# Moving eight-matmul filler groups, and one layer-norm step, within a software-pipelined attention block

## The chip, the cores and the metric

The kernel runs on one core of one Trainium2 chip. Its engines each run their own instruction queue in order: TensorE (PE; its weight loads are listed as PEld), VectorE (DVE), ScalarE (ACT), GpSimd (POOL) and SyncE (SP), which issues most DMAs. The metric is the device time of one execution in microseconds (us), lower is better.

## The reference

One block of a transformer with adaptive layer norm, over `x` of shape (8, 1024, 256), 16 heads of 16 channels:

```python
mod = (_silu(L0_c) @ L0_wmod).reshape(L0_c.shape[0], 6, 1, -1)
sa, ca, ga, sb, cb, gb = (mod[:, 0], mod[:, 1], mod[:, 2], mod[:, 3], mod[:, 4], mod[:, 5])
h = _layernorm(x, axis=-1) * (1 + ca) + sa
x = x + ga * _L0_attn_ref(h, ...)      # causal softmax attention, then w_out and b_out
h = _layernorm(x, axis=-1) * (1 + cb) + sb
x = x + gb * _L0_ffn_ref(h, ...)       # two mixes of h with the token before it:
                                       # sigmoid(xr W_r) * (relu(xk W_k)^2 W_v)
```

`ga` and `gb` are kept at least 0.25 away from zero. Everything is float32; the matmuls of projections are done as three products of high and low parts.

## The kernel before, in words

The program walks the 8 batches one after the other. A batch has four stages `s` = 0 to 3 (four heads each, and in the feed-forward part 256 of the 1024 tokens each), and a stage has 12 ticks `t` = 0 to 11. I write (s,t) for a tick. In every tick each engine has its own short list of work, written out by hand in the order in which it stands in the code, and the engines meet through semaphores. Four strands are interleaved:

- **Row strand**, for the next stage: TensorE makes scores by rows into four banks `row_ps` (`row_pair`, L1287), VectorE takes their maxima (`maximum`, L1044 with the causal mask, L1048 without). A bank is written again only when the maxima of the unit four places back are done (`row_bank`). Each tick has up to four units, two "early" and two "late".
- **Column strand**, for this stage: TensorE makes transposed scores into two banks `col_ps` (`score_columns`, L1246), ScalarE takes the exponentials into `weights` (L823), on diagonal blocks GpSimd zeroes the masked triangle (`select`, L669, two instructions for a tick, in ticks 0 to 3 and 8 to 11), and one tick later TensorE multiplies with the values into `val_ps` (`values`, L1309).
- **Front strand**, for the next batch: in stage 0 VectorE takes statistics of the batch's eight token tiles in four steps (`layernorm_stats`, L1082 and L1086, at the ticks STATS_STEPS), GpSimd turns them into 1/sqrt(var) and a shift in two steps (`rstd`, L655 to L660, four instructions each, at RSTD_STEPS), ScalarE normalises in stage 1, ticks 2 and 3 (NORM_STEPS, L867).
- **Back strand**, for the batch before: for each 256 tokens the output projection (step u=2), the second norm, and the feed-forward products `recept` (u=10), `key` (u=11), `value` (u=13). TensorE does each with high parts first (L1347, L1362) and then with low parts (L1353, L1368), for which GpSimd makes the low parts just before: `o_lo` (L703, u=2), `mix_lo` (L725, two instructions, u=10), `k_lo` (L729, u=13). At u=3 VectorE adds the projection to the residual (L1131).

`keep_load` (L1261) is filler: eight matmuls of 512 columns, two at a time on the two halves of the array, whose result is overwritten by the next column scores. They stand at (1,4), (2,3), (3,3) and (3,4) of every batch. Batch 0 has no back strand yet; the last batch has no next batch, so no front strand, and no row strand in its stage 3. After batch 7 a tail finishes its feed-forward part.

In GpSimd's body, the order inside a tick is: low parts and other work of the front and back strands, then `select`, then `rstd`, then the finishing adds (L741 to L751).

Of the kernel before, what the change touches and what calls it, by code (L numbers as in the profile page):

```python
# [66 lines left out]
COL_FIRST = [sum(len(n) for n in COL_HEADS[:t]) for t in range(STEPS + 1)]  # L67
# [20 lines left out]
assert sum(PER_STEP) == UNITS  # L88


LOAD_AT_ROWS, LOAD_AT_COLUMNS, LOADS = ((2, 3), (3, 3)), ((1, 4), (3, 4)), 4

SPLIT_STEP, STATS_STEPS, NORM_STEPS = 5, (5, 7, 8, 9), (2, 2, 3, 3)
RSTD_STEPS = ((0, 8), (0, 11))

V_EARLY, V_STEPS, QK_STEPS, T_STEPS = (7, 9), (0, 3), (4, 5, 7, 8), (3, 5, 7, 9)

# [12 lines left out]
def build(nc, x, w_in_t, w_out_t, b_out, w_r_t, w_k_t, w_v_t, mu_r, mu_k, c_t, wmod, out):  # L110
# [8 lines left out]
    with ExitStack() as ctx:  # L119
# [6 lines left out]
        def sem(name):  # L126
            return ctx.enter_context(nc.semaphore(name))
# [116 lines left out]
        exp_done = sem("exp_done")  # L244
# [75 lines left out]
        def attends(kind):  # L320
            return kind in ("start", "second", "mid", "last")

        def fronts(kind):
            return kind in ("first", "start", "second", "mid")
# [4 lines left out]
        def has_rows(kind, s):  # L329
            return fronts(kind) if s == G - 1 else attends(kind)  # L330

        def has_late(kind, s):

            return backs(kind) if s == 0 else attends(kind)
# [33 lines left out]
        def exp_index(b, s, c):  # L368

            return b * (COLS * G) + (COLS * s + c)  # L370

        def bank_of(position, period, banks):

            if position >= banks:
                return position % banks, banks
            last = max(p for p in range(period) if p % banks == position)
            return position, position + period - last
# [40 lines left out]
        def dense_units(b, kind):  # L418

            units = []  # L420
            for s, t, at in timeline(b, kind):
                f = front_unit(b, kind, s, t)
                if f:
                    units.append((s, t, f[0], f[2]))
                for item in at:
                    u = back_unit(*item)
                    if u and item[0] < B:
                        units.append((s, t, *u))
            return units
# [3 lines left out]
        def row_groups(t):  # L433

            first = sum(PER_STEP[:t])
            units = list(range(first, first + PER_STEP[t]))
            return units[:2], units[2:]
# [180 lines left out]
        def _(pool):  # L618
# [43 lines left out]
            def select(b, s, t):  # L662

                c0, c1 = COL_FIRST[t], COL_FIRST[t + 1]
                for part in range(2):
                    wait_apart(pool, "pool", exp_done, exp_index(b, s, c0 + (c1 - c0) // 2 * (part + 1)))
                    heads = slice(2 * part, 2 * part + 2) if c1 - c0 == 4 else slice(part, G, 2)
                    w = weights[:, t % 2, heads, 0:P]
                    nc.gpsimd.affine_select(out=w, in_=w, compare_op=ALU.is_ge, fill=0.0, base=0,  # L669
                                            pattern=[[0, 2], [1, P]], channel_multiplier=-1).then_inc(sel_done, 1)  # L670
# [82 lines left out]
            def body(b, kind):  # L753
                for s, t, at in timeline(b, kind):
# [5 lines left out]
                    if attends(kind) and t in DIAGONAL:  # L760
                        select(b, s, t)
                    if (s, t) in RSTD_STEPS and fronts(kind) and attends(kind):
                        half = RSTD_STEPS.index((s, t))
                        tiles = slice(4 * half, 4 * half + 4)
# [445 lines left out]
        def _(pe):  # L1210
# [17 lines left out]
            def stack_at(stack, rows, head, n0, n1):  # L1228

                half = n0 // HALF  # L1230
                return stack[rows, half, head // 2, n0 - HALF * half:n1 - HALF * half]
# [18 lines left out]
                        if i == len(heads) - 1:  # L1250
                            last.then_inc(cols_ready, 1)

            def keep_load(b, s, t, after):

                for n in range(LOADS):
                    for odd in range(2):
                        bank, ago = bank_of(COLS * s + COL_FIRST[t] + odd, COLS * G, COL_BANKS)
                        if n == 0:
                            pe.wait_ge(exp_done, exp_index(b, s, COL_FIRST[t + after] + odd) + (1 - ago))
                        rows = slice(ROW_TILE * odd, ROW_TILE * odd + MAX_AT)  # L1260
                        nc.tensor.matmul(col_ps[bank][:], stack_at(k_stack[s % 2], rows, odd, 0, P),  # L1261
                                         stack_at(q_stack[s % 2], rows, odd, 0, HALF), start=True, stop=True,
                                         skip_group_check=True)
# [181 lines left out]
            def row_scores(b, s, units):  # L1445

                for u in units[::2]:
                    row_pair(b, s, u)

            def body(b, kind):  # L1450
                dense = dense_units(b, kind)
                before = [None]
                if kind not in ("first", "start"):
                    before = [dense_units(b - 1, BEFORE[kind])[-1]]

                def claim_dense():

                    if before[0]:
                        pe.wait_ge(free[before[0][2]], before[0][3])
                    before[0] = dense.pop(0)  # L1460

                for s, t, at in timeline(b, kind):
                    cols = range(COL_FIRST[t], COL_FIRST[t + 1], 2) if attends(kind) else ()
                    early, late = row_groups(t) if has_rows(kind, s) else ([], [])

                    last = (b, s, t - 1) if t else (b - 1, G - 1, STEPS - 1) if s == 0 else (b, s - 1, STEPS - 1)
                    unit = front_unit(b, kind, s, t)

                    row_scores(b, s, early)
                    if (s, t) in LOAD_AT_COLUMNS and attends(kind):  # L1470
                        keep_load(b, s, t, 0)
                    for c in cols[:1]:
                        score_columns(b, s, t, c)
                    if attends(kind) if t else has_late(kind, s):
                        values(*last)
                    dense_step = unit or any(back_unit(*item) for item in at)
                    if dense_step:
                        row_scores(b, s, late)
                    for c in cols[1:]:
                        score_columns(b, s, t, c)  # L1480
                    if (s, t) in LOAD_AT_ROWS and attends(kind):
                        keep_load(b, s, t, 1)
                    if not dense_step:
                        row_scores(b, s, late)
                    if unit:
                        claim_dense()
                        front(unit)
                    for item in at:
                        if back_unit(*item):
                            if item[0] < B:  # L1490
                                claim_dense()
                            back(*item)

            open_first()
            pipeline(nc.tensor, body)


# [27 lines left out]
```

## Time and profile before

| | us |
|---|---|
| three runs | 1452.61, 1457.23, 1455.2 (median 1455.2) |
| the profiled execution's own time | 1452.61 |
| its span in the trace | 1450.9 |
| PE busy | 1323.6 (91%) |
| DVE busy | 1153.6 (80%) |
| ACT busy | 958.4 (66%) |
| POOL busy | 668.9 (46%) |

What the table means: some 1.7 us of the profiled time lie outside the span. A batch takes 167.4 us in the steady part (the filler of tick (2,3) stands at 482.84, 650.22 and 817.64). No engine is busy all the time; the program is a chain that goes back and forth between the engines, with TensorE on it for most of the time.

### The profile page before, as it was taken

The page shows a single profiled execution, that of the slowest core. Times are in us where ns is not written, and L with a number is a line of the kernel's source. Part 1 is how long each engine was busy: PE and PEld are TensorE (multiplying, and loading weights), DVE is VectorE, ACT ScalarE, POOL GpSimd, SP SyncE. Part 2 cuts the span into 40 slices and gives each one's busy share as a digit, 9 for nine tenths or more (in the row PEclk, how much of TensorE's full clock was granted, in tenths as well). Part 3 has the DMA queues.
Part 4 walks back from the last instruction along what each step waited for, and adds up shares of the span by engine and source line. Part 5 has one row for each costly group of instructions (what it writes and reads, how often), then busy time and mean ns, then how long its engine had stood idle before and what let it go on. Part 6 is the DMA issues. An engine that isn't in the chain of part 4 may idle for free.

```text
span 1450.9 us, 28255 instructions
## 1 busy us (share of the span) xinstructions
PE 1323.6 (91%) x9000; PEld 751.0 (52%) x9000; DVE 1153.6 (80%) x3627; ACT 958.4 (66%) x1916; POOL 668.9 (46%) x1042
## 2 busy tenths in 40 slices
PE   5799999999999999999999999999999999999855
PEld 5344444555555556555554556545555555544454
DVE  7879878987798888887889777987789877888244
ACT  2067656866777766777668666786767667667643
POOL 4023122654545354653545455554546545344554
PEclk9599989999999999999999999999999999999978
DMA  4322224222322224222232124322232223321110
GB/s 144 58 67 55 55 58 114 53 68 71 104 70 57 63 65 119 68 57 67 74 100 62 52 74 104 84 51 55 72 112 65 67 64 85 91 60 50 39 31 30
DMA packets 84133, 102.84 MB, mean 71 GB/s; under 512 B 20736, under 2 KB 49672, under 8 KB 83984
## 3 DMA queue, kind: packets, MB, share of 16 engines
q1 hardware_dynamic: 83408, 100.24, 26.1%
q8 instruction: 72, 1.18, 0.4%
q10 hardware_dynamic: 576, 0.79, 0.3%
q14 instruction: 77, 0.63, 0.2%
HBM read 31.74 MB, written 8.94 MB: 28 GB/s over the span
## 4 chain that ended last, share of the span: by engine, by line
PE 64%; ACT 12%; issue 6%; DVE 6%; POOL 5%; SPq 3%; DMA 3%; ACTq 0%; POOLq 0%; DVEq 0%
PE val_ps L1309 15%; PE col_ps L1246 14%; PE row_ps L1287 11%; ACT weights L823 8%; PE dense_ps L1347 5%; PE dense_ps L1319 4%; POOL weights L669 3%; PE dense_ps L1320 3%; PE dense_ps L1321 3%; SPq L498 2%; PE dense_ps L1353 2%; PE col_ps L1261 2%; PE dense_ps L1362 2%; PE dense_ps L1338 1%; ACT xn_c L867 1%
## 5 line engine op out<-in xcount | busy, mean ns | idle before, releaser
L823 ACT ACTIVATE weights<-col_ps 128x512 f32<-128x512 f32 (+2 forms) x1280 | 643.8, 556 | 267.3 <-PE col_ps L1246 251.4
L1044 DVE CUSTOM_DVE_ANT_0 row_ps<-row_ps,row_mask 128x128 f32<-128x128 f32 (+3 forms) x1024 | 476.6, 518 | 142.4 <-PE row_ps L1287 139.7
L669 POOL TENSOR_SCALAR_AFFINE_SELECT weights<-weights 128x256 f32<-128x256 f32 x512 | 213.7, 427 | 473.4 <-ACT weights L823 469.5
L1246 PE MATMUL col_ps<-q_stack,k_stack 64*128 64x512 f32 (+3 forms) x1536 | 394.2, 391 | 24.8 <-ACT weights L823 20.8
L1048 DVE TENSOR_REDUCE max_parts<-row_ps 128x1 f32<-128x512 f32 x512 | 329.4, 682 | 48.8 <-PE row_ps L1287 47.4
L1309 PE MATMUL val_ps<-weights,v_ones 128*32 128x512 f32 (+3 forms) x3072 | 329.8, 501 | 14.9 <-POOL weights L669 5.9
L1287 PE MATMUL row_ps<-k_stack,q_stack 62*128 62x512 f32 (+3 forms) x1536 | 328.5, 416 | 14.8 <-ACT v_ones L809 7.5
L1246 PEld LDWEIGHTS col_ps<-q_stack,k_stack 64*128 64x128 f32 x1536 | 206.2, 187 | 206.9 <-ACT weights L823 189.0
L1287 PEld LDWEIGHTS row_ps<-k_stack,q_stack 62*128 62x128 f32 x1536 | 160.4, 189 | 208.9 <-DVE max_parts L1044 71.7
L1044 DVE DVE_READ_ACCUMULATOR2_ANT max_parts<- 128x1 f32 x1024 | 145.3, 142 | 0.0
L1309 PEld LDWEIGHTS val_ps<-weights,v_ones 128*32 128x32 f32 x3072 | 61.4, 108 | 101.9 <-issue 59.9
L725 POOL TENSOR_TENSOR mix_lo<-mixed,mix_hi 128x512 fp32r<-128x512 f32 x64 | 81.6, 1295 | 17.1 <-ACT mix_hi L916 14.4
L718 POOL TENSOR_TENSOR h_diff<-h 128x512 f32<-128x512 f32 x32 | 33.3, 1040 | 109.5 <-ACT h L887 109.3
L1148 DVE SCALAR_TENSOR_TENSOR mixed<-h_diff,mus,h 128x256 f32<-128x256 f32 x128 | 63.5, 537 | 10.2 <-POOL h_diff L718 10.2
L1319 PE MATMUL dense_ps<-h_hi,w_hi 128*128 128x512 f32 x124 | 55.5, 448 | 3.0 <-POOL h_lo L644 3.0
L1076 DVE STREAM_TRANSPOSE max_rows<-max_parts 32x32 f32<-32x32 f32 x256 | 51.3, 200 | 4.9
L729 POOL TENSOR_TENSOR k_lo<-k_sq,k_hi 128x512 fp32r<-128x512 f32 x28 | 39.7, 1419 | 25.6 <-ACT k_hi L921 25.6
L1321 PE MATMUL dense_ps<-h_hi,w_lo 128*128 128x512 f32 x124 | 49.2, 396 | 0.0
L1320 PE MATMUL dense_ps<-h_lo,w_hi 128*128 128x512 f32 x124 | 49.1, 396 | 0.0
L679 POOL TENSOR_TENSOR h_lo<-h_full,h_hi 128x512 fp32r<-128x512 f32 x28 | 35.8, 1280 | 26.8 <-DVE h_full L1108 26.8
L897 ACT ACTIVATE h_diff<-dense_ps 128x512 f32<-128x512 f32 x28 | 16.7, 598 | 47.6 <-PE dense_ps L1368 47.6
L655 POOL TENSOR_SCALAR shift_c<-mv_c 128x2 f32<-128x2 f32 x32 | 8.6, 268 | 82.1 <-DVE mv_c L1086 81.7
(196 smaller groups left out, 1933.3 us busy)
## 6 DMA issues: line engine op xcount, KB each, us to landing
q_stack<-q_part SPq DMA_DIRECT2D x384, 64.0 KB, 2.2
k_stack<-k_part SPq DMA_DIRECT2D x372, 64.0 KB, 2.2
xa<-in_x SPq DMA_DIRECT2D x9, 1024.0 KB, 6.2
att<-val_out SPq DMA_DIRECT2D x64, 128.0 KB
recips<-recip_rows SPq DMA_DIRECT2D x32, 256.0 KB
xq<-in_x SPq DMA_DIRECT2D x28, 256.0 KB, 3.2
out<-xq SPq DMA_DIRECT2D x28, 256.0 KB, 2.1
q_stack<-max_rows SPq DMA_DIRECT2D x128, 8.0 KB
```

The costliest lines, as they stand in the source:

```text
L669: nc.gpsimd.affine_select(out=w, in_=w, compare_op=ALU.is_ge, fill=0.0, base=0, pattern=[[0, 2], [1, P]], channel_multiplier=-1).then_inc( ...
L725: nc.gpsimd.tensor_tensor(mix_lo[:, m], mixed[:, m], mix_hi[:, m].bitcast(F32), ALU.subtract).then_inc(mix_lo_done, 1)
L823: nc.scalar.activation(weights[:, t % 2, heads[0]:heads[-1] + 1:2, 0:q1 - q0], col_ps[bank][:, 0:n * (q1 - q0)].rearrange("p (h q) -> p h ...
L1044: last = nc.vector.tensor_tensor_reduce(out=scores, in0=scores, in1=row_mask[:, HALF - width:HALF], scale=1.0, scalar=MASKED, op0=ALU.add, ...
L1048: last = nc.vector.reduce_max(dest, bank[:, 0:len(heads) * width].rearrange("p (h k) -> p h k", h=len(heads)), AX_X)
L1246: last = nc.tensor.matmul(col_ps[bank][:, i * (q1 - q0):(i + 1) * (q1 - q0)], stack_at(k_stack[s % 2], rows, heads[i], P * j, P * (j + 1)) ...
L1287: last = nc.tensor.matmul(banks[odd][:, n * width:(n + 1) * width], stack_at(q_stack[stack], rows, heads[n], P * i, P * (i + 1)), stack_at ...
L1309: last = nc.tensor.matmul(val_ps[32 * h:32 * h + 32, q0 - base:q1 - base], v_ones[:, j, G * s + h].rearrange("p d a -> p (d a)"), weights[ ...
L1319: nc.tensor.matmul(dst, a_hi(c), b_hi(c), start=(c == 0), stop=False)
L1320: nc.tensor.matmul(dst, a_hi(c), b_lo(c), start=False, stop=False)
L1321: last = nc.tensor.matmul(dst, a_lo(c), b_hi(c), start=False, stop=(c == KC - 1))
L1347: nc.tensor.matmul(dense[:, i, :], a_hi[:, c, P * i:P * (i + 1)], w(part, at, D)(c), start=(part is w_hi and i == 0 and c == 0), stop=Fals ...
```

## The change

Three tables of numbers and one place in TensorE's list change.

1. The filler of ticks (2,3) and (3,3) stood in TensorE's list after the tick's column scores and values, and waited for the exponentials of the same tick. It now stands at the very start of the tick, ahead of the early row scores, and waits for the exponentials of the tick before. The fillers at (1,4) and (3,4) stay.
2. The fourth statistics step of VectorE goes from (0,9) to (0,11).
3. GpSimd's two `rstd` steps go from (0,8) and (0,11) to (0,9) and (1,0).

```diff
-LOAD_AT_ROWS, LOAD_AT_COLUMNS, LOADS = ((2, 3), (3, 3)), ((1, 4), (3, 4)), 4
+LOAD_AT_START, LOAD_AT_COLUMNS, LOADS = ((2, 3), (3, 3)), ((1, 4), (3, 4)), 4
-SPLIT_STEP, STATS_STEPS, NORM_STEPS = 5, (5, 7, 8, 9), (2, 2, 3, 3)
-RSTD_STEPS = ((0, 8), (0, 11))
+SPLIT_STEP, STATS_STEPS, NORM_STEPS = 5, (5, 7, 8, 11), (2, 2, 3, 3)
+RSTD_STEPS = ((0, 9), (1, 0))
...
-            def keep_load(b, s, t, after):
+            def keep_load(b, s, t):
...
-                            pe.wait_ge(exp_done, exp_index(b, s, COL_FIRST[t + after] + odd) + (1 - ago))
+                            pe.wait_ge(exp_done, exp_index(b, s, COL_FIRST[t] + odd) + (1 - ago))
...
+                    if (s, t) in LOAD_AT_START and attends(kind):
+                        keep_load(b, s, t)
                     row_scores(b, s, early)
                     if (s, t) in LOAD_AT_COLUMNS and attends(kind):
-                        keep_load(b, s, t, 0)
+                        keep_load(b, s, t)
...
-                    if (s, t) in LOAD_AT_ROWS and attends(kind):
-                        keep_load(b, s, t, 1)
```

**GpSimd, stage 0 from tick 8 to tick (1,1), batch 1 (the same in batches 2 to 6).** Before, word for word as the built program has it; `shift_a`, `var_a`, `rstd_a` are the `rstd` step, `weights` the selects:

```order
L669 AFFINE_SELECT weights<-weights 128x2x128 x2
L655 TENSOR_SCALAR shift_a<-mv_a 128x4
L656 TENSOR_SCALAR var_a<-mv_a 128x4
L658 TENSOR_TENSOR rstd_a<-var_a,neg_half 128x4
L660 TENSOR_TENSOR shift_a<-shift_a,rstd_a 128x4
L669 AFFINE_SELECT weights<-weights 128x2x128 x2
L725 TENSOR_TENSOR mix_lo<-mixed,mix_hi 128x512 x2
L669 AFFINE_SELECT weights<-weights 128x2x128 x4
L655 TENSOR_SCALAR shift_a<-mv_a 128x4
```

and now:

```order
L669 AFFINE_SELECT weights<-weights 128x2x128 x4
L655 TENSOR_SCALAR shift_a<-mv_a 128x4
L656 TENSOR_SCALAR var_a<-mv_a 128x4
L658 TENSOR_TENSOR rstd_a<-var_a,neg_half 128x4
L660 TENSOR_TENSOR shift_a<-shift_a,rstd_a 128x4
L725 TENSOR_TENSOR mix_lo<-mixed,mix_hi 128x512 x2
L669 AFFINE_SELECT weights<-weights 128x2x128 x6
L655 TENSOR_SCALAR shift_a<-mv_a 128x4
L656 TENSOR_SCALAR var_a<-mv_a 128x4
L658 TENSOR_TENSOR rstd_a<-var_a,neg_half 128x4
L660 TENSOR_TENSOR shift_a<-shift_a,rstd_a 128x4
L729 TENSOR_TENSOR k_lo<-k_sq,k_hi 128x512
```

The first `rstd` step stood between the selects of ticks 8 and 9 and now stands between the selects of tick 9 and `mix_lo` of tick 10; the second stood before the selects of (1,0) and now stands between them and `k_lo` of (1,1).

**TensorE, from the end of tick (2,2) to tick (2,4).** Before:

```order
L1353 MATMUL dense_ps<-w_hi,o_lo 128x256 x4
L1287 MATMUL row_ps<-k_stack,q_stack 128x512 x2
L1246 MATMUL col_ps<-q_stack,k_stack 128x128 x4
L1309 MATMUL val_ps<-weights,v_ones 32x256 x4
L1261 MATMUL col_ps<-q_stack,k_stack 128x512 x8
L1287 MATMUL row_ps<-k_stack,q_stack 128x512 x2
L1287 MATMUL row_ps<-k_stack,q_stack 128x128 x4
L1246 MATMUL col_ps<-q_stack,k_stack 128x512 x2
```

and now:

```order
L1353 MATMUL dense_ps<-w_hi,o_lo 128x256 x4
L1261 MATMUL col_ps<-q_stack,k_stack 128x512 x8
L1287 MATMUL row_ps<-k_stack,q_stack 128x512 x2
L1246 MATMUL col_ps<-q_stack,k_stack 128x128 x4
L1309 MATMUL val_ps<-weights,v_ones 32x256 x4
L1287 MATMUL row_ps<-k_stack,q_stack 128x512 x2
L1287 MATMUL row_ps<-k_stack,q_stack 128x128 x4
L1246 MATMUL col_ps<-q_stack,k_stack 128x512 x2
```

The eight fillers (L1261) moved ahead of the tick's early row scores, column scores and values; nothing else moved.

## Rows read from the trace of the kernel before

**Rows 1.** The page, parts 1 and 2: busy us, share, count; 40 slices.

```profile
PE 1323.6 (91%) x9000; PEld 751.0 (52%) x9000; DVE 1153.6 (80%) x3627; ACT 958.4 (66%) x1916; POOL 668.9 (46%) x1042
PEclk9599989999999999999999999999999999999978
```

**Rows 2.** Windows: stretch, its us, busy us (count) by engine, PEclk, DMA share, GB/s.

```profile
191.00:1347.00 1156.00, 1097.60 (x7692) 616.51 (x7684) 959.66 (x3067) 816.15 (x1641) 563.90 (x884) 1.00 0.28 73
180.00:191.00 11.00, 10.52 (x56) 4.81 (x60) 8.33 (x38) 5.75 (x13) 2.44 (x6) 0.61 0.35 86
```

**Rows 3.** Chain that ended last, ticks (0,10) and (0,11), batch 3: start, us, what.

```profile
591.32 0.90 POOL mix_lo L725
...
593.80 0.79 POOL weights L669 x2
594.59 0.04 issue
594.63 0.64 PE val_ps L1309 x8
```

**Rows 4.** Timeline, stage 0, batch 3: start us, us, what [idle before <-releaser].

```profile
587.69 0.25 POOL L655 TENSOR_SCALAR shift_a<-mv_a 128x4 f32<-128x4 f32 x1
...
589.59 0.20 POOL L660 TENSOR_TENSOR shift_a<-shift_a,rstd_a 128x4 f32<-128x4 f32 x1
589.73 0.41 POOL L669 TENSOR_SCALAR_AFFINE_SELECT weights<-weights 128x256 f32<-128x256 f32 x1
...
590.82 0.41 POOL L669 TENSOR_SCALAR_AFFINE_SELECT weights<-weights 128x256 f32<-128x256 f32 x1 [0.68 <-ACT weights L823]
...
591.32 2.53 POOL L725 TENSOR_TENSOR mix_lo<-mixed,mix_hi 128x512 fp32r<-128x512 f32 x2
...
592.02 0.74 DVE L1082 BATCH_NORM_STATS2 stats_a<-xa 128x6 f32<-128x256 f32 x2
...
592.91 0.25 DVE L1086 BATCH_NORM_AGGREGATE mv_a<-stats_a 128x2 f32<-128x6 f32 x2
...
593.12 0.64 PE L1353 MATMUL dense_ps<-w_hi,mix_lo 128*128 128x256 f32 x4
...
594.63 0.64 PE L1309 MATMUL val_ps<-weights,v_ones 128*32 128x256 f32 x8 [0.28 <-POOL weights L669]
```

**Rows 5.** The same timeline, ticks (1,0) and (1,1).

```profile
599.37 0.43 DVE L1044 CUSTOM_DVE_ANT_0 row_ps<-row_ps,row_mask 128x256 f32<-128x256 f32 x1 [0.95 <-PE row_ps L1287]
...
600.00 0.41 POOL L669 TENSOR_SCALAR_AFFINE_SELECT weights<-weights 128x256 f32<-128x256 f32 x1 [0.77 <-ACT weights L823]
...
600.86 1.22 DVE L1163 TENSOR_TENSOR att_n<-att,recips 128x1024 f32<-128x1024 f32 x1
...
601.44 1.79 POOL L729 TENSOR_TENSOR k_lo<-k_sq,k_hi 128x512 fp32r<-128x512 f32 x1 [1.03 <-ACT k_hi L921]
...
603.60 0.64 PE L1353 MATMUL dense_ps<-w_hi,k_lo 128*128 128x256 f32 x4
```

**Rows 6.** Timeline of batch 3, tick (2,3): the `k_lo` before it, then the tick.

```profile
642.83 1.27 POOL L729 TENSOR_TENSOR k_lo<-k_sq,k_hi 128x512 fp32r<-128x512 f32 x1 [1.03 <-ACT k_hi L921]
...
649.05 0.50 PE L1287 MATMUL row_ps<-k_stack,q_stack 62*128 62x512 f32 x2
...
649.58 0.69 DVE L1048 TENSOR_REDUCE max_parts<-row_ps 128x1 f32<-128x512 f32 x1 [0.23 <-PE row_ps L1287]
...
650.22 1.44 PE L1261 MATMUL col_ps<-q_stack,k_stack 62*128 62x512 f32 x8
...
650.78 0.69 DVE L1048 TENSOR_REDUCE max_parts<-row_ps 128x1 f32<-128x512 f32 x1
...
651.69 0.44 PE L1246 MATMUL col_ps<-q_stack,k_stack 64*128 64x512 f32 x1
...
651.73 0.33 PE L1287 MATMUL row_ps<-k_stack,q_stack 62*128 62x128 f32 x2
```

**Rows 7.** Timeline of the last batch, ticks (3,3) and (3,4): both filler groups in one row.

```profile
1356.42 2.35 PE L1261 MATMUL col_ps<-q_stack,k_stack 62*128 62x512 f32 x16
...
1358.39 0.61 PE L1246 MATMUL col_ps<-q_stack,k_stack 64*128 64x512 f32 x2
```

**Rows 8.** Timeline of batch 0: ticks (0,9) to (0,11), then (2,3).

```profile
105.86 0.41 POOL L669 TENSOR_SCALAR_AFFINE_SELECT weights<-weights 128x256 f32<-128x256 f32 x1 [0.66 <-ACT weights L823]
...
107.79 0.41 POOL L669 TENSOR_SCALAR_AFFINE_SELECT weights<-weights 128x256 f32<-128x256 f32 x1 [0.44 <-issue]
...
108.25 0.64 PE L1309 MATMUL val_ps<-weights,v_ones 128*32 128x256 f32 x8 [0.47 <-POOL weights L669]
...
152.45 0.50 PE L1287 MATMUL row_ps<-k_stack,q_stack 62*128 62x512 f32 x2 [0.43 <-DMA k_stack<-k_part]
```

## The prediction

> **What bounds the kernel now.** I read the page first, for the shares: TensorE is busy 91% of the span, VectorE 80%, ScalarE 66%, GpSimd 46% [rows 1]. TensorE is not at its peak in that time, so I went on to the windows: from 191 to 1347 us the granted clock is full (2.4 GHz) and TensorE has 1097.6 of 1156 us busy [rows 2]. The program has fixed lists for each engine, so a share says little; what counts is which engine is late at each meeting. The chain that ended last tells that. In most ticks it runs through TensorE, but in ticks (0,10) and (0,11) it runs through GpSimd: `mix_lo`, then the two selects, and then the `values` matmuls start 0.04 us after the selects [rows 3]. So GpSimd, with only 46% busy, has no slack at that place, and the change puts work just ahead of it. Then I read the timeline of one middle batch around each moved piece. Batches 1 to 6 have both the next batch's norm and the feed-forward part, and repeat this pattern.
>
> **The first `rstd` step, (0,8) to (0,9).** Before, it ran from 587.69, and the select behind it began at 589.73 [rows 4]: it holds GpSimd's queue for 2.04 us. There it cost nothing on the path, since the second select of tick 9 (590.82) waited another 0.68 us for exponentials. Now it stands behind that select and ahead of `mix_lo`. That select cannot start earlier, so everything behind it on GpSimd comes 2.04 us later: `mix_lo` at 593.36 instead of 591.32, its first half (2.53/2 = 1.27 us) done at 594.63, the selects of tick 10 done at 596.62 instead of 594.58 (593.80 + 0.79 = 594.59 in [rows 3]). TensorE needs the first half at 593.12 and would get it at about 594.68 (1.56 us wait), and then the selects at 594.63, where it already waited 0.28 us for them [rows 4]; it gets them at 596.67. The two waits are not added: the later one holds, 2.04 us. What is behind TensorE in its queue are the `key` product, the row and column scores of (1,0), and so the exponentials and maxima; all come later together, and I see no other engine with work stored up that would win the time back. In batches 1 to 6: 6 x 2.04 = 12.2 us. Below that the bound is what later waits of TensorE on things that do not move would absorb (none are seen, so I allow half, 6 us).
>
> In batch 0 there is no `mix_lo`, but the selects of tick 10 come behind the step: the second select of tick 9 ends at 105.86 + 0.41 = 106.27, plus 0.08, 2.04 and two selects of 0.41 gives 109.2, against 108.20 now (107.79 + 0.41), and the `values` at 108.25 already waited on them [rows 8]. 1.0 us.
>
> **The second `rstd` step, (0,11) to (1,0).** It leaves a place where it delayed nobody and now starts behind the second select of (1,0), which ends at 600.41 [rows 5], both on the old clock of that batch. It runs to 602.55; `k_lo` of (1,1), which now starts at 601.44, follows. With 1.27 us, what `k_lo` takes elsewhere [rows 6], it ends at 603.82, and TensorE's L1353 at 603.60 starts 0.05 later, 603.87: 0.3 us. With the 1.79 us that it takes in this place it would end at 604.34, 0.8 us. I take 0.3, since the 1.79 us stood beside VectorE's `att_n` product (600.86 to 602.08) [rows 5], and the new place is behind it. 6 x 0.3 = 1.8 us, bounds 0 and 4.8. The Trainium skill ("GPSIMD Engine Reference", its table of properties) says that GpSimd's SBUF interfaces are shared with VectorE and contend with VectorE instructions that have two SBUF inputs. `att_n` has two, so by that rule too the 1.27 us are right, and the rows of 1.79 against 1.27 us agree; without the rule the sum would be 3 us more. ScalarE needs the two steps only in (1,2) and (1,3), more than 5 us later: free.
>
> **The statistics step on VectorE, (0,9) to (0,11).** It takes 592.02 to 593.16, 1.14 us [rows 4]. In its new place VectorE would start the maxima of (1,0) 1.1 us later, and it has an idle gap of 0.95 us right behind those four maxima, at 599.37, for which it waits on TensorE [rows 5]. So it costs at most 0.2 us, and nothing since TensorE is itself 2 us late by then. At its old place nobody waits for VectorE: the TensorE rows there name GpSimd [rows 4]. 0 us, bounds -1 and +1 us in all seven batches.
>
> **The filler of (2,3) and (3,3).** Eight fillers take (1358.39 - 1356.42)/2 = 0.98 us of TensorE [rows 7], before and after. The question is what is behind them. Before, TensorE was at 649.05 with the early row scores, VectorE started on them at 649.58, then the residual add, then the second maximum (650.78 to 651.47), and the next tick's row scores, which need that bank, started at 651.73, with the column scores at 651.69 and later beside them [rows 6]. In between TensorE had column scores, values, the filler (650.22) and the late row scores. So two paths of the same length, 2.6 us, run side by side from 649.05: TensorE's own work with the filler in it, and VectorE's chain. The filler was nearly hidden in VectorE's chain. Now it stands ahead of the fork. VectorE starts 0.98 us later, TensorE then has 0.98 us less to do in the meantime and waits for VectorE. The slack was 0.1 us (651.73 - 651.47 = 0.26 us, of which I take 0.16 for the handing over). So 0.88 us a place; I take 0.85, as some of VectorE's chain behind is not tight. Bounds: 0 (the fork is elsewhere) and 0.98. The places are (2,3) and (3,3) of batches 1 to 6 and (2,3) of batch 7: 13 x 0.85 = 11.0 us. Three more are milder. In batch 0 the filler can run in a wait of 0.43 us for a DMA [rows 8], and there is no residual add in VectorE's chain: 0.4 us for each of two. In batch 7 (3,3) has no row scores, and filler simply changes place with equal work: 0.2 us. Together 12.0 us.
>
> **The sum** against the profiled execution's own time, 1452.6: 12.2 + 1.0 + 1.8 + 0 + 12.0 = 27.0, so 1479.6 us. That execution was the fastest of three; the median is 1455.2, 2.6 us above.
>
> **The rivals.**
> - *Only one of the two large terms is on the path.* GpSimd's alone gives 1452.6 + 15.0 = 1467.6; the filler's alone 1452.6 + 12.0 = 1464.6. For it speaks that the chain in the (2,3) tick is read as all TensorE; against it that the times of both paths agree within 0.1 us.
> - *The clock falls in places.* In the steady part it never fell. Before 191 it fell once, in a thin stretch between two batches: 180 to 191 at a mean of 0.61 [rows 2], so 11 x 0.39 = 4.3 us of full-speed clock lost. The change leaves TensorE waiting 1.6 and 0.5 us in (0,10) and (0,11), and in (2,3) and (3,3) it moves filler out of the middle of a thin stretch. If that brings one such fall in half of the six batches, 3 x 4.3 = 13 us more, 1492.5. The Trainium skill ("TensorE: Matmul & The Clock Gate", What's actually happening) states that "the default state is throttled, and activity releases the throttle"; it speaks against thinning out TensorE's work, and the steady part's full clock neither confirms nor denies it.
> - *Faster.* If VectorE's chain is not what holds the row scores of tick 4, the filler at the start delays nothing, and the late row scores, the maxima on VectorE and the column scores of tick 4 no longer have it directly ahead of them: up to 0.98 us is won at 13 places, 12.7 us. It would have to be joined by a free ride of `rstd` on GpSimd. 1452.6 - 12.7 = 1439.9. This decides when the row scores of (2,4) have more than 0.98 us of slack against VectorE; the rows show 0.1.
> - *No change*: both steps are absorbed within their batch, 1452 to 1456.
>
> **How the numbers follow.** Forecast, both terms, 0.62. One term alone 0.16. Clock falls on top 0.15. Faster 0.04. No change 0.03. The range goes from the single-term cases, 1465, to the clock case, 1493; the forecast's own bounds (half of the GpSimd term, filler 0.5 to 0.98 us) lie within it. About 0.3% (4 us) is what a measurement of this kernel can tell from no change. Faster 0.04, same 0.03, slower 0.93.
>
> **What would show it.** In the new trace, middle batch: L1353 from `mix_lo` with about 1.5 us of TensorE idle before it, released by GpSimd's `mix_lo`, then 0.5 to 0.7 us more before the 256-wide `values` of (0,11). The wait of `values` on selects grows. In (2,4) and (3,4) the 128-wide row scores wait some 0.9 us for VectorE's L1048. A batch takes 167.4 + 2.3 + 1.7 = 171.4 us. `k_lo` in (1,1) takes 1.3 us instead of 1.8. I am wrong if the batch period is under 169 us, if the row scores of tick 4 do not wait, or if the granted clock falls in the middle.

## The result: 1495.4 us against 1456.2, and the profile after

The changed kernel is slower: 1495.38 us median (1492.14 to 1501.97) against 1456.22 for the kernel before (1452.61 to 1462.43), a ratio of 1.027 with a 95% interval of 1.022 to 1.032. Taken again beside the experiments it gave 1499.99 against 1461.07, 1.028 (1.024 to 1.032). My forecast was 1479.6 with a range to 1493.0: the direction is right, the time lies outside. The profiled execution took 1493.7 us, 41.1 more than the profiled one of before; I had summed 27.0.

The page after, busy times and the granted clock, which answer to [rows 1]:

```profile
PE 1339.4 (90%) x9000; PEld 759.3 (51%) x9000; DVE 1153.5 (77%) x3627; ACT 958.3 (64%) x1916; POOL 666.9 (45%) x1042
PEclk9599999999999999999999999999999999999978
```

The engines other than TensorE do the same work in a longer span, so the time is in waits. TensorE issues the same 9000 matmuls; its busy time grows by 15.8 us, and a good part of that stands where the clock was low (below), as in the products of L1362, which go from 58.2 to 65.4 us. Over the whole trace TensorE now stands idle for 10.9 us ahead of the row scores for VectorE's L1048, 8.4 us for `mix_lo` and 4.3 us for `k_lo`; before, these were 0.7, 0.0 and 0.1 us.

The timeline of batch 3 in ticks (0,9) to (0,11), which answers to [rows 4]:

```profile
605.27 0.25 POOL L655 TENSOR_SCALAR shift_a<-mv_a 128x4 f32<-128x4 f32 x1
...
605.97 1.05 POOL L658 TENSOR_TENSOR rstd_a<-var_a,neg_half 128x4 f32<-128x4 f32 x1 [0.15 <-POOL var_a L656]
...
607.32 2.50 POOL L725 TENSOR_TENSOR mix_lo<-mixed,mix_hi 128x512 fp32r<-128x512 f32 x2
...
608.64 0.74 PE L1353 MATMUL dense_ps<-w_hi,mix_lo 128*128 128x256 f32 x4 [1.40 <-POOL mix_lo L725]
...
610.61 0.64 PE L1309 MATMUL val_ps<-weights,v_ones 128*32 128x256 f32 x8 [0.63 <-POOL weights L669]
```

`mix_lo` starts 2.05 us after the step does, TensorE stands still for 1.40 us before L1353 and for 0.63 us before the values. Against the timeline of before L1353 is 15.52 us late and the values 15.98 us, while TensorE's instructions just before are 13.96 us late (the values of tick (0,9) start at 605.24 against 591.28): the first step costs 2.0 us.

Ticks (1,0) and (1,1) of the same batch, which answer to [rows 5]:

```profile
616.84 1.22 DVE L1163 TENSOR_TENSOR att_n<-att,recips 128x1024 f32<-128x1024 f32 x1
...
617.17 1.80 POOL L658 TENSOR_TENSOR rstd_a<-var_a,neg_half 128x4 f32<-128x4 f32 x1 [0.15 <-POOL var_a L656]
...
619.26 1.27 POOL L729 TENSOR_TENSOR k_lo<-k_sq,k_hi 128x512 fp32r<-128x512 f32 x1
...
620.59 0.74 PE L1353 MATMUL dense_ps<-w_hi,k_lo 128*128 128x256 f32 x4 [0.85 <-POOL k_lo L729]
```

`k_lo` takes 1.27 us, as forecast. But the power instruction of the `rstd` step (L658) takes 1.80 us, against the 1.05 us of the same instruction in (0,9), shown above. L1353 of `k_lo` is now 620.59 - 603.60 = 16.99 us late: 1.0 us more than the values were.

Tick (2,3) in the timeline, which answers to [rows 6]: filler, early row scores, VectorE's first maximum, then the next tick's row and column scores:

```profile
666.04 1.19 PE L1261 MATMUL col_ps<-q_stack,k_stack 62*128 62x512 f32 x8
...
667.07 0.39 PE L1287 MATMUL row_ps<-k_stack,q_stack 62*128 62x512 f32 x2
...
667.50 0.69 DVE L1048 TENSOR_REDUCE max_parts<-row_ps 128x1 f32<-128x512 f32 x1 [1.10 <-PE row_ps L1287]
...
669.44 0.43 PE L1287 MATMUL row_ps<-k_stack,q_stack 62*128 62x128 f32 x3 [0.75 <-DVE max_parts L1048]
...
669.61 0.55 PE L1246 MATMUL col_ps<-q_stack,k_stack 64*128 64x512 f32 x2
```

VectorE waits 1.10 us where it waited 0.23, and TensorE then waits 0.75 us for the second maximum. The fork is there. From the first TensorE instruction of the tick to the first column score of the next: before, from the early row scores at 649.05 to 651.69, 2.64 us; now, from the filler at 666.04 to 669.61, 3.57 us. That is 0.93 us more.

What the forecast's sum had left out is the clock. Windows of the changed kernel, with the granted clock after the busy times; the first is the steady part, the other two are pieces of it:

```profile
250.00:1340.00 1090.00, 1015.62 (x7010) 572.85 (x7009) 877.92 (x2798) 747.04 (x1503) 525.19 (x820) 0.99 0.27 71
434.00:438.00 4.00, 3.55 (x20) 2.79 (x20) 3.44 (x15) 0.51 (x2) 1.17 (x4) 0.58 0.36 85
782.00:787.00 5.00, 4.37 (x32) 3.21 (x28) 3.76 (x16) 1.29 (x4) 1.58 (x5) 0.66 0.31 72
```

In the steady part of before the clock was full from 193 us on [rows 2]. Now it falls to its low level (1.2 GHz) for short stretches of 3.4 us each (2 x 0.42 x 4 in the second row), nine of them in the steady part. Five stand right behind TensorE's stalls in (0,10) and (0,11), as at 434 and 782, one in each of five batches; the other four (at 526, two in a row, 1137 and 1171) stand elsewhere. The trace of before is one of its fastest executions, so the two traces alone overstate how much the clock changed; the next section has the averages.

### The profile page after: what moved, and what is told of

It reads as the page before. It is cut to its first block, busy times and chain, and to the rows that moved or that the text cites. A ratio compares the mean times of both kernels' runs of the same rounds, so it can differ in the third digit from the quotient of the medians.

```text
span 1492.0 us, 28255 instructions
## 1 busy us (share of the span) xinstructions
PE 1339.4 (90%) x9000; PEld 759.3 (51%) x9000; DVE 1153.5 (77%) x3627; ACT 958.3 (64%) x1916; POOL 666.9 (45%) x1042
## 4 chain that ended last, share of the span: by engine, by line
PE 64%; ACT 12%; POOL 7%; issue 7%; DVE 6%; SPq 2%; DMA 2%; ACTq 0%; POOLq 0%; DVEq 0%
PE val_ps L1309 15%; PE col_ps L1246 14%; PE row_ps L1287 11%; ACT weights L823 7%; PE dense_ps L1347 5%; PE dense_ps L1319 4%; PE dense_ps L1321 3%; PE dense_ps L1320 3%; POOL weights L669 3%; PE dense_ps L1362 2%; PE dense_ps L1353 2%; SPq L498 2%; PE col_ps L1261 2%; PE dense_ps L1338 1%; ACT xn_c L867 1%
## 5 line engine op out<-in xcount | busy, mean ns | idle before, releaser
L1246 PE MATMUL col_ps<-q_stack,k_stack 64*128 64x512 f32 (+3 forms) x1536 | 394.1, 392 | 24.5 <-ACT weights L823 21.5
L1048 DVE TENSOR_REDUCE max_parts<-row_ps 128x1 f32<-128x512 f32 x512 | 328.1, 682 | 58.9 <-PE row_ps L1287 57.4
L1287 PE MATMUL row_ps<-k_stack,q_stack 62*128 62x512 f32 (+3 forms) x1536 | 328.4, 419 | 25.4 <-DVE max_parts L1048 10.9
L1309 PE MATMUL val_ps<-weights,v_ones 128*32 128x512 f32 (+3 forms) x3072 | 333.4, 506 | 18.1 <-POOL weights L669 9.2
L894 ACT ACTIVATE mix_out<-dense_ps 128x512 f32<-128x512 f32 x28 | 16.8, 598 | 49.1 <-PE dense_ps L1353 49.1
L729 POOL TENSOR_TENSOR k_lo<-k_sq,k_hi 128x512 fp32r<-128x512 f32 x28 | 36.3, 1295 | 21.5 <-ACT k_hi L921 21.5
```

What stands on the lines that cost most here:

```text
L1048: last = nc.vector.reduce_max(dest, bank[:, 0:len(heads) * width].rearrange("p (h k) -> p h k", h=len(heads)), AX_X)
L1246: last = nc.tensor.matmul(col_ps[bank][:, i * (q1 - q0):(i + 1) * (q1 - q0)], stack_at(k_stack[s % 2], rows, heads[i], P * j, P * (j + 1)) ...
L1287: last = nc.tensor.matmul(banks[odd][:, n * width:(n + 1) * width], stack_at(q_stack[stack], rows, heads[n], P * i, P * (i + 1)), stack_at ...
L1309: last = nc.tensor.matmul(val_ps[32 * h:32 * h + 32, q0 - base:q1 - base], v_ones[:, j, G * s + h].rearrange("p d a -> p (d a)"), weights[ ...
```

## How executions are compared

Beside the experiments, in three rounds, the kernel before ran 67 times, and its times lie between 1452.0 and 1471.9 us, much wider than I had taken from three. Each execution comes with its mean granted clock c. Since the clock has two levels, full and half, the time spent at the low one is 2 x (1 - c) x time. For the kernel before it lies between 73 and 135 us, and time and low-clock time go together with a correlation of 0.94. In its one trace, with 79 us, 38 us stand near the start, between 37 and 77 us, 10 at 182 to 193, and the rest in the tail; where the others have theirs was not recorded. A common slope over all kernels and 164 executions is 0.28 us of time for 1 us of low clock (standard error 0.01). With it I give for each kernel two numbers: the ratio as measured, and "steps", its difference from the kernel before at equal low-clock time, with 95% half-width. (For the changed kernel's first four runs, fit and mean low clock take in the profiled execution as a fifth, the median does not.) Each ratio is against the kernel before in the same round; "steps" is against all its runs, which differ by up to 1.3 us between the rounds at equal low-clock time. The slope is a fit, so "steps" carries its assumption that low-clock time costs the same in every kernel and at every place; it should not be trusted much below 2 us.

| kernel | median us (runs) | ratio, 95% | mean low clock, us | steps, us |
|---|---|---|---|---|
| before | 1459.3 (67) | | 104 | 0 |
| changed | 1495.4 / 1500.0 (4 + 4) | 1.027 / 1.028 | 126 / 135 | 29.5 / 30.9 +- 1.8 |
| filler_only | 1477.9 (4) | 1.011 (1.005 to 1.017) | 118 | 13.4 +- 1.7 |
| norm_only | 1479.8 (4) | 1.014 (1.009 to 1.018) | 115 | 16.9 +- 1.7 |
| first_step_only | 1484.0 (4) | 1.016 (1.011 to 1.020) | 134 | 14.3 +- 1.8 |
| second_step_only | 1468.1 (10) | 1.005 (1.003 to 1.008) | 105 | 7.2 +- 1.1 |
| second_step_later | 1464.0 (10) | 1.004 (1.002 to 1.006) | 108 | 3.0 +- 1.1 |
| filler_after_rows | 1461.2 (10) | 1.002 (0.999 to 1.004) | 111 | 0.0 +- 1.1 |
| no_filler_3 | 1465.1 (10) | 1.003 (1.000 to 1.006) | 118 | 0.6 +- 1.1 |
| filler_in_stall | 1497.2 (4) | 1.026 (1.022 to 1.031) | 123 | 31.7 +- 1.7 |
| filler_at_1_10 | 1456.7 (10) | 0.998 (0.995 to 1.001) | 94 | -0.2 +- 1.1 |
| select_between | 1460.3 (10) | 1.001 (0.999 to 1.004) | 113 | -3.4 +- 1.1 |
| both | 1456.4 (12) | 0.997 (0.995 to 0.999) | 101 | -3.1 +- 1.0 |

## The experiments: each part alone

**filler_only.** The filler's move alone, on the kernel before.

```diff
-LOAD_AT_ROWS, LOAD_AT_COLUMNS, LOADS = ((2, 3), (3, 3)), ((1, 4), (3, 4)), 4
+LOAD_AT_START, LOAD_AT_COLUMNS, LOADS = ((2, 3), (3, 3)), ((1, 4), (3, 4)), 4
...
+                    if (s, t) in LOAD_AT_START and attends(kind):
+                        keep_load(b, s, t)
                     row_scores(b, s, early)
```

> The kernel before with only the filler of (2,3) and (3,3) moved to the start of the tick. Theory (the filler now stands ahead of the fork between TensorE and VectorE's maxima, and 0.85 us at 13 places comes onto the path): 12 us over the kernel before, about 1465 against 1452.6, the 128-wide row scores of (2,4) and (3,4) wait about 0.7 to 0.9 us for VectorE's L1048, and the granted clock stays full in the steady part. Rival (the filler matters through the clock): no such wait, or the clock falls in the steady part and the time is 18 us or more above.

Measured: 1.011, 17.0 us in the medians, steps 13.4 us, where the forecast's term was 12.0. But the clock does fall in the steady part, once in each of batches 1 to 6, at the same place: in (1,10), right behind a stall of TensorE that the kernel before has as well. From its timeline:

```profile
640.06 0.38 PE L1347 MATMUL dense_ps<-w_hi,mix_hi 128*128 128x256 f32 x1 [1.56 <-DVE h_full L1108]
```

and from its windows, in batches 3 and 4 (the granted clock is 0.57 of full):

```profile
640.50:644.50 4.00, 4.00 (x26) 2.84 (x25) 1.48 (x6) 1.26 (x3) 2.10 (x5) 0.57 0.00 0
811.00:815.00 4.00, 4.00 (x27) 2.80 (x25) 1.51 (x5) 1.26 (x3) 2.14 (x4) 0.57 0.00 0
```

So each theory had half of it: the wait at the fork is there in its predicted size, and the clock falls, but not at the moved filler.

**norm_only, first_step_only, second_step_only.** The rest of the change, whole and in halves.

norm_only:

```diff
-SPLIT_STEP, STATS_STEPS, NORM_STEPS = 5, (5, 7, 8, 9), (2, 2, 3, 3)
-RSTD_STEPS = ((0, 8), (0, 11))
+SPLIT_STEP, STATS_STEPS, NORM_STEPS = 5, (5, 7, 8, 11), (2, 2, 3, 3)
+RSTD_STEPS = ((0, 9), (1, 0))
```

first_step_only, with the statistics where they were:

```diff
-RSTD_STEPS = ((0, 8), (0, 11))
+RSTD_STEPS = ((0, 9), (0, 11))
```

second_step_only, with the statistics at (0,11):

```diff
-RSTD_STEPS = ((0, 8), (0, 11))
+RSTD_STEPS = ((0, 8), (1, 0))
```

> The kernel before with only the norm's steps moved (statistics (0,9) to (0,11), the two GpSimd steps to (0,9) and (1,0)), filler as before. Theory: 2.0 us a batch for the first step, 1.0 us a batch for the second in six batches, 1.0 us in batch 0, and on top some clock falls right after TensorE's stall in (0,10) and (0,11), 1.5 us each in about five batches: 19 + 7 = 26 us over the kernel before. Rival (the clock falls come from the moved filler): 19 us over, with the clock full in the steady part.

> The kernel before with only the first GpSimd step moved, (0,8) to (0,9). Theory: mix_lo and the selects of tick 10 come 2.0 us later in six batches, 1.0 us in batch 0, so 13 us, and up to 7 us more for clock falls after the stall: 13 to 20 us over. Rival (the wait is absorbed later in the batch): under 6 us. Rival (no clock falls without the moved filler or second step): 13 us with a full clock.

> The kernel before with the last statistics step at (0,11) and the second GpSimd step at (1,0); the first step stays at (0,8). Theory: the pow of the step (L658) runs beside VectorE's att_n and takes 1.8 us instead of 1.05, k_lo behind it takes 1.27 instead of 1.79 and is done late, so that TensorE waits about 1.0 us in (1,1) in six batches: 6 us over. My forecast had 0.3 us there: 2 us over. If the statistics step costs something of its own, the maxima of (1,0) are waited for.

Measured steps: 16.9, 14.3 and 7.2 us; in the medians 18.9, 23.1 and 7.3 us over the kernel before. Two of the three expectations did not hold as written: norm_only was to be 26 us over with falls or 19 with a full clock, and was 19 over with five falls in the steady part, none of them right behind the stall of (0,10), which stands in every one of its batches; first_step_only was to be 13 to 20 over and was 23, with the most low clock of the four. second_step_only was 7 over, near the 6 of its theory and not the 2 of my forecast. The first step cost what its queue order says (13.2 us forecast for it with batch 0). The second cost 7.2, not the 1.8 of my forecast. The timeline of second_step_only, batch 3:

```profile
604.44 1.22 DVE L1163 TENSOR_TENSOR att_n<-att,recips 128x1024 f32<-128x1024 f32 x1
604.76 1.80 POOL L658 TENSOR_TENSOR rstd_a<-var_a,neg_half 128x4 f32<-128x4 f32 x1 [0.15 <-POOL var_a L656]
606.87 1.27 POOL L729 TENSOR_TENSOR k_lo<-k_sq,k_hi 128x512 fp32r<-128x512 f32 x1
...
608.20 0.74 PE L1353 MATMUL dense_ps<-w_hi,k_lo 128*128 128x256 f32 x4 [0.86 <-POOL k_lo L729]
```

14.3 + 7.2 is 21.5, and both together gave 16.9: more than the half-widths allow. Batch by batch the lateness of the marked instructions adds up well (2.0 + 1.0 = 3.0 us in batch 3 of norm_only), so I put the difference down to the fit; that is not shown. filler_only and norm_only give 30.3 us together, and the change has 30.2 (the mean of its two entries).

**filler_in_stall.** The changed kernel with filler where TensorE waits for `mix_lo`.

```diff
+                if meanwhile:
+                    meanwhile()              # keep_load in (0,10), batches 1 to 6
                 pe.wait_ge(a_lo_done, count)
```

> The changed kernel with eight more filler matmuls in (0,10) of batches 1 to 6, after the high parts of recept and ahead of the wait for mix_lo, where TensorE stands still for 1.4 us. They take 0.98 us, so they cost no time by themselves. Theory (the clock falls right behind this stall because TensorE does too little there, 1.5 us each in five batches): the falls at (0,11) are gone, and the time is 5 to 8 us below the changed kernel, about 1487. Rival (the falls come from elsewhere, or do not cost what the stretched matmuls suggest): same time as the changed kernel within 3 us.

Measured: no gain, 1497.2 us. The filler was free, since L1353 still starts when `mix_lo` lets it:

```profile
607.11 1.21 PE L1261 MATMUL col_ps<-q_stack,k_stack 62*128 62x512 f32 x8
608.60 0.74 PE L1355 MATMUL dense_ps<-w_hi,mix_lo 128*128 128x256 f32 x4 [0.27 <-POOL mix_lo L725]
```

Windows of the same kernel:

```profile
303.00:307.00 4.00, 3.66 (x22) 3.33 (x22) 1.03 (x4) 0.82 (x2) 2.43 (x4) 0.57 0.02 4
476.00:481.00 5.00, 4.00 (x26) 3.42 (x26) 2.12 (x5) 1.67 (x4) 3.09 (x4) 0.66 0.01 3
```

The falls behind the stall of (0,10) are gone, and in their place the clock falls at 303, 477, 651 and 825 us, one batch apart, at (1,10), behind its stall of 1.56 us; there are others at 269, 876, 1173 and 1310. My expectation of 5 to 8 us failed: filling one thin place left the other.

## The experiments: the mechanisms by themselves

**second_step_later.** The second step one tick on, away from `att_n`: `RSTD_STEPS = ((0, 8), (1, 1))`, statistics at (0,11).

> The kernel before with the last statistics step at (0,11) and the second GpSimd step at (1,1) instead of (1,0), first step at (0,8). Theory (pow is slow only beside att_n): pow takes 1.05 us again, k_lo stands where it stood and takes 1.79 us, o_lo of (1,2) comes 2 us later and its L1353 waits 0.2 to 0.3 us: 1 to 2 us over the kernel before, where the same step at (1,0) cost 1.0 us a batch. Rival (the step costs TensorE 1 us wherever it stands on GpSimd's list after (0,11)): 6 us over.

Measured: steps 3.0 us against 7.2 at (1,0), 4.9 us in the medians: above the 1 to 2 us expected, but well under what the step costs at (1,0). Its timeline:

```profile
605.18 1.22 DVE L1163 TENSOR_TENSOR att_n<-att,recips 128x1024 f32<-128x1024 f32 x1
605.76 1.78 POOL L729 TENSOR_TENSOR k_lo<-k_sq,k_hi 128x512 fp32r<-128x512 f32 x1 [1.03 <-ACT k_hi L921]
...
609.04 1.05 POOL L658 TENSOR_TENSOR rstd_a<-var_a,neg_half 128x4 f32<-128x4 f32 x1 [0.15 <-POOL var_a L656]
```

In these traces whichever GpSimd instruction stands beside `att_n` takes about 0.5 to 0.75 us more: `k_lo` 1.78 here, and the power instruction is back at 1.05. The step is cheap there, so GpSimd's order is not expensive as such.

**filler_after_rows.** The filler behind the early row scores: `LOAD_AT_COLUMNS = ((1, 4), (2, 3), (3, 3), (3, 4))`, none at the start.

> The kernel before with the filler of (2,3) and (3,3) moved up, but only to behind the early row scores and ahead of the column scores. Theory (the loss of the moved filler comes from VectorE's maxima starting later): VectorE starts on time, the 128-wide row scores of (2,4) and (3,4) do not wait, no time is lost at the fork, a batch stays at 167.4 us. Rival (the filler was free only where TensorE waited for exponentials at the end of the tick): 0.4 to 0.9 us a place as with the filler at the start, a batch of 168.5 to 169.2 us.

Measured: steps 0.0 us, ratio within noise. Tick (2,3) of batch 3:

```profile
654.29 0.49 PE L1287 MATMUL row_ps<-k_stack,q_stack 62*128 62x512 f32 x2
...
654.63 1.08 PE L1261 MATMUL col_ps<-q_stack,k_stack 62*128 62x512 f32 x8
654.82 0.69 DVE L1048 TENSOR_REDUCE max_parts<-row_ps 128x1 f32<-128x512 f32 x1 [0.18 <-PE row_ps L1287]
...
656.38 0.81 PE L1287 MATMUL row_ps<-k_stack,q_stack 62*128 62x512 f32 x6
656.93 0.56 PE L1246 MATMUL col_ps<-q_stack,k_stack 64*128 64x512 f32 x2
```

From the early row scores to the next column scores 2.64 us, as before. The same eight matmuls, two matmuls later in the list, cost nothing: what counted was that VectorE was started late.

**no_filler_3.** The filler of (2,3) and (3,3) left out (`LOAD_AT_ROWS = ()`).

> The kernel before without the filler of (2,3) and (3,3) (16 groups, 15.7 us of TensorE work). Theory of the fork (VectorE's maxima hold the next tick's row scores, so the filler is hidden): a batch is at most 0.2 us shorter for each place, 2 to 3 us in all at equal clock, and more low-clock time may eat it. Rival (TensorE's own list is what counts there): 0.9 us a place, 12 to 14 us faster at equal clock.

Measured: steps 0.6 us, median slower by 0.3%. TensorE waits where the filler was; the same place:

```profile
657.45 0.50 PE L1287 MATMUL row_ps<-k_stack,q_stack 62*128 62x512 f32 x2
...
659.93 0.44 PE L1287 MATMUL row_ps<-k_stack,q_stack 62*128 62x128 f32 x3 [0.74 <-DVE max_parts L1048]
660.10 0.56 PE L1246 MATMUL col_ps<-q_stack,k_stack 64*128 64x512 f32 x2
```

So 15.7 us of TensorE's work were hidden in VectorE's chain, within the 1.1 us of the fit, and the mean time at the low clock is 14 us higher without them.

**select_between.** Started from [rows 3]: GpSimd's selects ahead of the second `mix_lo`.

```diff
                     for m in range(2):
                         ...                  # mix_lo, one half
+                        if m == 0 and not tail:
+                            select(b, s, u)
...
-                    if attends(kind) and t in DIAGONAL:
+                    if attends(kind) and t in DIAGONAL and not (backs(kind) and t == 10):
```

> The kernel before with one order changed on GpSimd: in the tens ticks with a back strand, the two selects stand between the two mix_lo instructions instead of behind them. Theory (GpSimd is on the chain there): the values of (s,11) no longer wait 0.28 us for the selects, the second mix_lo comes 0.8 us later, at about 594.65, and is needed only at about 596.2: 28 places, 0.28 us each, 7 to 8 us below the kernel before, a batch of 166.3 us. Rival: the wait is ended by something else at the same time (the exponentials, or the second mix_lo), and nothing is won.

Measured: steps -3.4 us, half of what was expected, and none in the median. The values at (0,11) start 0.01 us after their time of before, in a batch that was 0.35 us late until then, so the 0.3 us are there in stage 0, and stage 2 gives 0.3 again. In stages 1 and 3 there was nothing to win: in batch 3 of before the `values` of (1,11) and (3,11) do not wait for the selects. The expectation had counted the wait of 0.28 us in all 28 places; at the 14 of stages 0 and 2 it makes 4 us. The mean low-clock time is 9 us higher, which at the slope takes back 2.6 us.

**filler_at_1_10 and both.** Filler in the stall of (1,10), into two row banks that are free, alone and with select_between.

```diff
+                            if (s, t) == (1, 10) and fronts(kind) and item == (b, 1, 10):
+                                keep_load_rows(b, s, t)
                             if item[0] < B:
                                 claim_dense()
```

> The kernel before with eight more filler matmuls in (1,10) of batches 1 to 6, where TensorE stands still for 1.56 us until VectorE has emptied dense_ps. They take 0.98 us into two row banks that are free by then, so they cost nothing by themselves. Theory (a large part of the run-to-run spread of the kernel before is clock falls right behind this stall): time at the low clock falls, and with 0.27 us per us of low clock the median comes 3 to 6 us below the kernel before. Rival (a fall suppressed in one place turns up in another, as in the changed kernel with filler in its stall): same time within 2 us.

> The selects between the mix_lo instructions and the filler of (1,10) together, on the kernel before. If both count: 5 to 9 us below the kernel before. If a fall of the clock only changes its place: 3 us below, what the selects give at equal low-clock time.

Measured: filler_at_1_10 has steps of -0.2 us, the least low clock of all kernels (94 us, 84 to 105; 10 us less than before, +- 6), and a median 4.3 us under the kernel before beside it, with an interval that still touches 1. In `both` the interval does not: 0.997 (0.995 to 0.999), 1456.38 us against 1461.07, the one kernel here that beats both of the case, by 0.3%. In filler_at_1_10 the stall of 1.56 us has become work and 0.42 us of waiting, and the clock stays full from 250 to 1300 us. Its trace does not show a fall taken away, as the trace of before has none there either; what speaks for the filler is the mean low-clock time. In the trace of `both` the clock falls three times between 250 and 1300 us, at 597, 765 and 1099, where TensorE is not stalled: its only wait in the 15 us before 597 is one of 0.32 us. Timeline and then window of filler_at_1_10 (L1407 is its new filler), and a window of `both`:

```profile
637.09 1.20 PE L1407 MATMUL row_ps<-q_stack,k_stack 62*128 62x512 f32 x8
638.71 0.39 PE L1347 MATMUL dense_ps<-w_hi,mix_hi 128*128 128x256 f32 x1 [0.42 <-DVE h_full L1108]
```

```profile
250.00:1300.00 1050.00, 1007.06 (x7064) 568.42 (x7061) 877.25 (x2804) 747.08 (x1504) 525.96 (x817) 1.00 0.28 74
```

```profile
594.00:606.00 12.00, 11.48 (x78) 6.93 (x80) 9.79 (x38) 9.41 (x19) 7.90 (x11) 0.86 0.36 92
```

**after_again.** The changed kernel beside these: 38.9 us over the kernel before in the medians, within the 34 to 40 expected.

> The changed kernel once more, beside the others on the same chip. If the time lost is steps plus clock, 30 us over the kernel before at equal low-clock time, and the rest by how much more low-clock time it has: 34 to 40 us over in the medians.

## Why the prediction was wrong in size, point by point

The median came out 15.8 us above the forecast of 1479.6. Two terms of the sum were wrong: the second `rstd` step was sized at 1.8 us instead of 6 to 7, and the clock stood at nothing. By the fit the 15.8 us are about 3.2 us of steps, 7 us because the sum started from an execution with little low clock, and 6 us for the changed kernel's extra low-clock time (126 us against a mean of 104 before, at 0.28), together 16.

- *The first `rstd` step on GpSimd:* right in place and size. Forecast 2.04 us a batch, 2.0 in the trace; 13.2 us in all, 14.3 +- 1.8 alone.
- *The second `rstd` step:* right place, wrong size. I took 0.3 us a batch and 0.8 as the bound. It was 1.0 (6.1 us instead of 1.8, and 7.2 measured alone). The step that failed is the choice "the new place is behind `att_n`". That holds for `k_lo`, and it did take 1.27 us, but the step in front of it now stood beside `att_n` itself. The sum itself had the step running from 600.41 to 602.55, across `att_n`'s 600.86 to 602.08. I moved one instruction out of the contention and forgot to ask which one moved in.
- *Statistics on VectorE:* costs nothing in batch 3: the values of (0,11) and those of (1,0) are equally late (15.98 and 15.97 us). No run moved it by itself.
- *The filler:* right. Fork, wait for L1048 (0.75 us where 0.9 was said) and size (12.0 forecast, 13.4 +- 1.7 measured), and shown from three sides by filler_only, filler_after_rows and no_filler_3.
- *The sum of the steps:* 27.0 forecast, about 30.2 measured (mean of two).
- *The clock:* this is the larger miss. I summed nothing for it and gave 0.15 to a case with it. The profiled pair has 2 x 0.027 x 1452.6 = 78 us at the low clock before and 2 x 0.039 x 1493.7 = 117 after; 39 us x 0.28 = 10.9 us, and 30.2 + 10.9 = 41.1, which is the difference of the pair; that it fits to the tenth is luck, as the clocks have three digits. About 7 us of that are not the change at all: the profiled execution of before had 78 us of low clock where that kernel's mean is 104, so I added my sum to a time from the fast end. The three runs shown, 1452.61 with the other two 2.6 and 4.6 above, already hinted at it, and I named the 2.6 us without using it. From the median 1455.2 the same sum would have given 1482.
- The rival "the clock falls in places" gave 1492.5 by a price of 4.3 us a fall. Falls came in most batches, nine in the steady part and not three, but cost about 0.8 to 1.7 us each (in filler_only TensorE's lateness grows from 6.3 to 7.7 us across the one in batch 3; in the changed kernel a batch with one fall adds 5.7 to 6.5 us of lateness where batch 3, without one, adds 4.9). It comes near the time by luck: a price some three times too high on a third of the falls. The price was misread: the stretch of 180 to 191 us has 2 x 0.39 x 11 = 8.6 us at the low level against 3.4 in a fall here, and all of its lost clock was counted as lost time. Nor did the clock fall only once before 191 us: the page shows it low near the start as well [rows 1].
- The other rivals fell: both large terms are on the path, and nothing was absorbed. In batch 3, which has no fall, TensorE's lateness grows by 4.9 us (2.0 for the first step, 1.0 for the second, twice 0.93 for the filler), so it takes 172.3 us against the 171.4 forecast. Of the three signs of being wrong that the prediction names, one came: the granted clock fell in the middle.

What is open: why the changed kernel has more low-clock time than the kernel before (26 us on average, +- 9), and what part the stall of (0,10) has in it: norm_only has the same stall, and in its trace no fall right behind it. Many falls come back at one place from batch to batch, and filling that place brought them up at another. Which places are hit differs between the two traces of the changed kernel (one has falls at 526 us, the other at 620 and 654); what decides it was not found out. That the low clock costs 0.28 us for each us rests on the fit: no run changed the clock alone.

The Trainium skill ("TensorE: Matmul & The Clock Gate", What's actually happening) says that activity releases the throttle. One kernel agrees with its direction: in filler_in_stall no fall stands behind the stall of (0,10), where the changed kernel has one in five batches. But its low-clock time did not go down by more than the scatter (123 us against 126 and 135), and its time was no shorter.

## What to carry to other kernels

An engine with 46% busy can be the one that everyone waits for in two ticks of twelve: look at the chain of waits tick by tick before putting anything ahead of what stands on it. Filler was free here behind the matmuls that start the other engine's chain; the same eight matmuls ahead of them cost 13 us. When executions of the kernel before spread by 1%, sum against their middle and not against the profiled one, and ask what the spread consists of.

## What the runs showed of the hardware

- A small GpSimd instruction beside VectorE's two-input product `att_n` (128 x 1024 elements, 1.22 us) was stretched as much as a large one: the power of 128 x 4 elements from 1.05 to 1.80 us, `k_lo` of 128 x 512 from 1.27 to 1.79.
- The clock fell right behind stalls of TensorE of only 1.40 and 1.56 us, and the same stalls passed without a fall elsewhere: the 1.40 us in batch 3 of the changed kernel and in all six batches of norm_only, the 1.56 us of (1,10) in the trace of before. In `both` it fell with no wait above 0.32 us in the 15 us before.
- By the fit over 164 executions a microsecond at the low clock cost 0.28 us here. A single fall of 3.4 us in filler_only cost 1.4 us. Why it is less than half is not shown.
